# Duplicating the first two chunks of dt and u with engine copies instead of DMAs, and loading B from ScalarE's queue

## The chip, the cores and the metric

The kernel runs on the 8 cores of one Trainium2 chip. Each core computes 2 of the 16 images, alone, with no exchange between cores. The time is the device time of the slowest core in microseconds. The kernel before takes 819.16 us (median of 3 runs, 818.02 to 819.67).

## The reference, cut to what matters

Each image (128 channels, 32 x 32 = 1024 positions) goes through windowed attention with an MLP, then through a two-directional Mamba block, then through a mixture of 8 experts. The change lies in the Mamba block. Per direction:

```
dbc = xs @ x_proj_w.T                       # 1024 tokens; 16 + 16 + 16 columns: dt rank, B, C
dt  = softplus(dbc[:, :16] @ dt_proj_w.T + dt_proj_b)      # 256 channels
dA  = exp(dt[..., None] * A)                # 16 states per channel
dBu = dt[..., None] * B[:, None, :] * xs[..., None]
h_t = dA_t * h_(t-1) + dBu_t                # the scan over the 1024 tokens
y   = sum over states of h * C  +  xs * D
```

## The kernel before, in words

**Tiling.** Tokens lie along a tile's columns, channels on the 128 partitions. 256 channels are 2 blocks (BLK). The scan takes two states at once (SPP = 2): partitions 0 to 63 carry one state and partitions 64 to 127 another, of the same 64 channels. So dt and u (u = dt * xs) are needed in two arrangements per block, called slots 2b and 2b + 1: in slot 2b both halves of the partitions hold channels 0 to 63 of the block, in slot 2b + 1 both hold channels 64 to 127. They are computed once, on 128 partitions, into slot 2b; then three DMAs per chunk rearrange them. A chunk is one direction, one block and one half of the columns (512); there are 8 per image. `double_first` (L428) waits for u of the chunk and issues two DMAs, from the high partitions of slot 2b to the low and to the high partitions of slot 2b + 1. `double_second` (L439) waits until both have landed and issues the third, which overwrites the high partitions of slot 2b with the low ones. Each moves dt and u together.

**The scan.** It has 32 steps per image (2 directions x 2 blocks x 8 pairs of states), with two units each, i = 0 and 1. At step k:

- TensorE spreads a pair of rows of B over the partitions into PSUM (`spread`, L808),
- VectorE multiplies u by it (`product`, L1381: 128x1024, into PSUM), twice,
- ScalarE computes exp(dt * A) (`decays`, L1133: 128x1024), twice,
- VectorE runs the scan instruction (`states`, L1401), twice,
- GpSimd multiplies the states by a row pair of C that a DMA spread (`c_load`, L515; the product is L1617), twice,
- TensorE sums over the states (`sum_states`, L834).

From step 15 on GpSimd takes the second product of every odd step from VectorE (L1607). Its B comes by DMA (`b_load`, L526) into a single buffer, so a load waits for the previous product. In the first 12 steps ScalarE and GpSimd also compute the softplus of chunks 2 to 7 (L1092 to L1109, L1589 to L1598), and GpSimd computes their u (L452). Eight buffers limit how far the engines run apart: 4 for decays (NDA), 6 for states (NHB), 2 for C (NC).

**Before the scan.** Chunks 0 and 1 (direction 0, block 0: what the first step needs) are made by VectorE: softplus (L1355, L1357, L1359) and u (L452) per chunk. Then VectorE takes the remainders of the B and C rows of direction 1 (L1337), and adds the bias to four dt chunks of direction 1 out of PSUM (`raw`, L1347, behind TensorE's L787). The DMAs of chunk 0 go out from SyncE's queue, those of chunk 1 from ScalarE's. The first product on VectorE and the first decay on ScalarE wait for all six.

**Order of the work.** It is written out by hand: one list of stages (PRE for image 0, LAST for image 1, then the scan steps) that each engine runs through, and SyncE's own list. In it, SyncE at step k issues the load of B for step k + 3 (where one is due), the load of C for step k + 2, then a second copy of an earlier chunk, then first copies of a new one (`INPUTS_AT` names the chunks). Each engine and each queue issues strictly in order: what stands behind a waiting instruction waits as well.

Of the kernel before, what the change touches and what calls it, by code (L numbers as in the profile page):

```python
# [14 lines left out]
ACT = mybir.ActivationFunctionType  # L15
# [5 lines left out]
N = SIDE * SIDE  # L21
HALF = 512
HALVES = N // HALF
# [9 lines left out]
DIRS, BLK, STATES, TAPS, RANK = 2, 2, 16, 4, 16  # L33
BC = 2 * STATES
XROWS = 3 * BC + RANK
SPP = 2
CG = C // SPP
SG = BLK * SPP
PAIRS_S = STATES // SPP
STEPS = DIRS * BLK * PAIRS_S  # L40
# [6 lines left out]
THIRDS_AT, POOL_FROM = 10, 15  # L47
# [31 lines left out]
TURNS = [("turn a", 0), ("weigh a", 0), ("turn a", 1), ("scores b", 0), ("weigh a", 1), ("scores b", 1)]  # L79
AFTER = ["softmax b", "turn b", "weigh b", "out", "ln2 centered", "ln2 rstd"]  # L80
PRE = ["project 0", "gates 0", "conv 0", "project 1", "conv 1",
       "convolved 0", "gates 1", "x_proj 0", "dt 0", "convolved 1", "softplus", "x_proj 1", "dt 1", "scan begins"]

LAST = ["convolved 0", "x_proj 0", "dt 0", "convolved 1", "softplus", "x_proj 1", "dt 1", "scan begins"]

IN_ORDER = ["project 0", "gates 0", "project 1", "gates 1"], ["project 0", "gates 0", "gates 1", "project 1"]
POST = ["out_proj", "ln5 centered", "ln5 rstd", "logits", "gate rows"]
# [66 lines left out]
def at_step(k):  # L154

    return k // (BLK * PAIRS_S), k // PAIRS_S % BLK, k % PAIRS_S


def pool_makes(k, i):

    return k % 2 == 1 and k >= POOL_FROM and i == SPP - 1


def pool_products(k):

    return sum(pool_makes(j, SPP - 1) for j in range(k))
# [33 lines left out]
def build(nc, x, w, out):  # L200
    with ExitStack() as ctx:
# [7 lines left out]
        def sem(name, count):  # L209

            s = ctx.enter_context(nc.semaphore(name))
            per[s] = count
            return s

        def signal(s, img, k=0):

            return img * per[s] + k
# [164 lines left out]
        sp_relu, sp_less = sem("sp_relu", SP - BEFORE), sem("sp_less", SP - BEFORE)  # L382
        dt_ready, u_ready = sem("dt_ready", SP), sem("u_ready", SP)
        DUPS = 3 * 16
        dup = [sem(f"dup_{hf}", DIRS * BLK * DUPS) for hf in range(HALVES)]
        bc_stored = sem("bc_stored", 16 * DIRS)
        c_loaded = [sem(f"c_loaded_{i}", 16 * SPP * STEPS // NC) for i in range(NC)]
        b_loaded, ub_pool = sem("b_loaded", 16 * SPP * pool_products(STEPS)), sem("ub_pool", pool_products(STEPS))
# [37 lines left out]
        def double_first(queue, img, k):  # L426

            d, hf, b = at_chunk(k)  # L428
            queue.wait_ge(u_ready, signal(u_ready, img, k + 1))
            cols = slice(HALF * hf, HALF * hf + HALF)  # L430
            before = DUPS * (BLK * d + b)
            if img or d or b:

                queue.wait_ge(dup[hf], signal(dup[hf], img, before))
            own, other = (dt_u[d][:, :, 2 * b + i, cols] for i in range(SPP))
            queue.dma_start(other[0:CG], own[CG:2 * CG]).then_inc(dup[hf], 16)
            queue.dma_start(other[CG:2 * CG], own[CG:2 * CG]).then_inc(dup[hf], 16)

        def double_second(queue, img, k):  # L439

            d, hf, b = at_chunk(k)
            cols = slice(HALF * hf, HALF * hf + HALF)
            queue.wait_ge(dup[hf], signal(dup[hf], img, DUPS * (BLK * d + b) + 32))
            own = dt_u[d][:, :, 2 * b, cols]
            queue.dma_start(own[CG:2 * CG], own[0:CG]).then_inc(dup[hf], 16)

# [16 lines left out]
        def _(sp):  # L463
# [50 lines left out]
                    row = STATES + SPP * pr + j  # L514
                    sp.dma_start(cb[CG * j:CG * j + CG, k % NC, :], bc_dram[img, d, row:row + 1, :].to_broadcast([CG, N])).then_inc(c_loaded[k % NC], 16)  # L515

            def b_load(img, k):

                d, _, pr = at_step(k)
                if k == POOL_FROM:  # L520
                    sp.wait_ge(in_psum, signal(in_psum, img + 1))
                else:
                    sp.wait_ge(ub_pool, signal(ub_pool, img, pool_products(k)))
                for j in range(SPP):
                    row = SPP * pr + j
                    sp.dma_start(b_sb[CG * j:CG * j + CG, :], bc_dram[img, d, row:row + 1, :].to_broadcast([CG, N])).then_inc(b_loaded, 16)  # L526

            for img in range(IMAGES):
                bc_store(img, 0)
                c_load(img, 0)  # L530
                double_first(sp, img, 0)
                double_second(sp, img, 0)
                bc_store(img, 1)
                c_load(img, 1)
                for k in range(STEPS):
                    if k + 3 < STEPS and pool_makes(k + 3, SPP - 1):
                        b_load(img, k + 3)
                    if k + NC < STEPS:
                        c_load(img, k + NC)
                    for c in INPUTS_AT.get(k - 1, ()):  # L540
                        double_second(sp, img, c)
                    for c in INPUTS_AT.get(k, ()):
                        double_first(sp, img, c)
                if img == 0:
                    weights(0, range(EXPERTS))
# [373 lines left out]
        def _(act):  # L919
# [202 lines left out]

            def decays(img, k):
                d, b, pr = at_step(k)
                if pr == 0:
                    for hf in range(HALVES):
                        act.wait_ge(dup[hf], signal(dup[hf], img, DUPS * (BLK * d + b + 1)))
                for i in range(SPP):
                    if unit(k, i) >= NDA:
                        act.wait_ge(h_scanned, signal(h_scanned, img, unit(k, i) - NDA + 1))  # L1130
                    if pool_makes(k, i):
                        act.wait_ge(h_scanned, signal(h_scanned, img, unit(k - 1, i) + 1))
                    act.activation(u_banks(i) if pool_makes(k, i) else da[:, unit(k, i) % NDA, :], dt[d][:, SPP * b + i, :], ACT.Exp,  # L1133
                                   scale=a_neg[:, d, SPP * b + i, pr:pr + 1]).then_inc(da_ready, 1)

            def scan_begins(img, k):
                double_first(act, img, 1)
                double_second(act, img, 1)
                act.wait_ge(a_done, 1)
                decays(img, 0)  # L1140

            def scan(img, k):
                if k == 0:
                    middles(img, 0)
                    middles(img, 1)
                if k < 2 * (SP - BEFORE):
                    for part in ((0, 1) if k % 2 == 0 else (2,)):
                        softplus(img, BEFORE + k // 2, part)
                if k + 1 < STEPS:
                    decays(img, k + 1)  # L1150

            def ln5_centered(img, k):
                squares((0, 2), sq5, cen["ln5"], sqd["ln5"], signal(cen["ln5"], img))
# [29 lines left out]
        def _(dve):  # L1183
# [154 lines left out]
                return stage  # L1338


            def raw(d):

                def stage(img, k):
                    for c in range(CHUNKS):
                        _, hf, b = at_chunk(c)
                        dve.wait_ge(dt_psum, signal(dt_psum, img, CHUNKS * d + c + 1))
                        dve.tensor_scalar(half(dt[d][:, 2 * b, :], hf), ps[:, dt_bank(img, d, c), :], dt_b[:, d, b:b + 1], None,  # L1347
                                          ALU.add).then_inc(sp_raw, 1)
                return stage
# [17 lines left out]
            def product(img, k, i):  # L1367

                d, b, pr = at_step(k)
                if pr == 0 and i == 0:  # L1370
                    for hf in range(HALVES):
                        dve.wait_ge(dup[hf], signal(dup[hf], img, DUPS * (BLK * d + b + 1)))
                if i == 0:
                    dve.wait_ge(b_psum, signal(b_psum, img, k + 1))
                if k == 0:

                    dve.wait_ge(sp_raw, signal(sp_raw, img, SP))
                else:

                    dve.wait_ge(h_scanned, signal(h_scanned, img, unit(k - 1, i) + 1))  # L1380
                dve.tensor_tensor(u_banks(i), u[d][:, SPP * b + i, :], ps[:, B_BANK:B_BANK + HALVES, :].rearrange("p f t -> p (f t)"),  # L1381
                                  ALU.mult).then_inc(ub_ready, 1)
# [103 lines left out]
            def summed(img, j):  # L1486
                hf, e, hbk = at_expert(j)
                if e + hbk == EXPERTS:
# [3 lines left out]
            stages = {"fold head": fold_head, "ln1 rstd": ln1_rstd, "qk": qk, "v": v, "scores a": shifts(0), "softmax a": sums(0),  # L1492
                      "scores b": shifts(2), "softmax b": sums(2), "out": residual, "ln2 rstd": ln2_rstd, "fc2": fc2,
                      "fold mamba": fold_mamba, "ln3 rstd": ln3_rstd, "conv 0": conv(0), "conv 1": conv(1),
                      "x_proj 0": remainders(0), "dt 0": raw(0), "softplus": softpluses, "x_proj 1": remainders(1), "dt 1": raw(1), "scan": scan, "out_proj": out_proj,
                      "ln5 rstd": ln5_rstd, "logits": gate, "gate rows": gate_rows, "hidden": hidden, "summed": summed}
            for name, img, k in SCHEDULE:
                if name in stages:
# [3 lines left out]
        def _(pool):  # L1502
# [71 lines left out]
            def middles(img, k):  # L1574
                for hf in range(HALVES):
# [5 lines left out]
                    for to, rows in ((half(parts[:, 0, :], hf), slice(32, 64)), (mid_b[:, hf, :], slice(64, 96))):  # L1581
                        pool.tensor_tensor(to[rows, :], rest[rows, hf, :], eps[rows, 3:4].to_broadcast([32, HALF]),
                                           ALU.mult).then_inc(mid_ready, 1)

            def log1p(img, k):

                at = k % 2
                pool.wait_ge(sp_less, signal(sp_less, img, k - BEFORE + 1))
                pool.tensor_tensor(sp_t[:, at, :], sp_t[:, at, :], sp_e[:, at, :], ALU.subtract).then_inc(sp_bracket, 1)  # L1589
                pool.wait_ge(sp_bracket, signal(sp_bracket, img, k + 1))  # L1590
                pool.tensor_tensor(sp_t[:, at, :], sp_l[:, at, :], sp_t[:, at, :], ALU.subtract).then_inc(sp_log1p, 1)
# [41 lines left out]
            def hidden(img, i):  # L1633
                if not DVE_WEIGHS(img, i):
# [3 lines left out]
                    if img or i:  # L1638
# [1 line left out]
                    pool.tensor_tensor(hx[i % NX], hx[i % NX], cwb[:, n % NW, :], ALU.mult).then_inc(e_weighted, 1)  # L1640

            stages = {"v": v, "softmax a": softmax_a, "softmax b": softmax_b, "ln3 rstd": ln3_rstd,
                      "x_proj 0": middles, "scan": scan, "hidden": hidden}
            for name, img, k in SCHEDULE:
                if name in stages:
                    stages[name](img, k)
# [62 lines left out]
```

## Time and profile before

| | us |
|---|---|
| time, median of 3 runs | 819.16 (818.02 to 819.67) |
| the profiled execution: its time | 822.78 |
| the profiled execution: span of the slowest core (core 3) | 821.0 |
| spans of the other cores | 807.4 to 818.2 |
| busy: VectorE, TensorE, GpSimd, ScalarE | 607.1, 581.0, 500.9, 370.6 |

The span is from the first to the last instruction of the core. Shares over the whole span say little here, since the stages differ: the attention and the MLPs until 132 us, the preparation of image 0 until 181 us, its scan until 404 us, a part of the experts until 470 us, the preparation of image 1 until 498 us, its scan until 715 us, and the rest of the experts. A row of the timeline gives the start, the busy time, the engine, the line, and in brackets how long the engine sat idle before it and what released it. Consecutive instructions of one group are merged (x2, x3), and a row's time then runs from the start of the first to the end of the last.

### The profile page before, as it was taken

How to read it: one execution, taken by the hardware profiler on the slowest of the kernel's cores; microseconds unless marked ns; L12 is line 12 of the kernel's file. 1: busy time of each engine (PE TensorE's matmuls, PEld its weight loads, DVE VectorE, ACT ScalarE, POOL GpSimd, SP SyncE). 2: the span in 40 equal slices, each digit the busy share in tenths (PEclk: the TensorE clock that was granted, in tenths of full speed). 3: DMA queues.
4: the chain of work that ended last, by engine and by line, in shares of the span. 5: the costliest groups of instructions: out<-in, count | busy, mean ns of one | idle time of the engine just before them, and what ended most of it. 6: DMA issues, size and time to landing. Idle time of an engine off the chain costs nothing. (4 is left out here: it accounts for less than half of the span.)

```text
span 821.0 us, 6134 instructions; the slowest of 8 cores (807.4 to 821.0 us)
## 1 busy us (share of the span) xinstructions
PE 581.0 (71%) x1944; PEld 213.4 (26%) x1944; DVE 607.1 (74%) x510; ACT 370.6 (45%) x487; POOL 500.9 (61%) x279
## 2 busy tenths in 40 slices
PE   6866999945575656556699993666655564699998
PEld 2733543311110111111243331111111111144443
DVE  1498425959999889999548477999979999713443
ACT  3423657738654132342365357755223324153432
POOL 1494001208999988988404824999989989636000
PEclk9889999956767577796799975667568787799999
DMA  8000000141632785545003142443486454402221
GB/s 248 3 1 1 1 1 0 32 109 53 141 89 77 161 185 135 129 108 130 24 0 54 51 102 64 116 115 77 106 195 161 127 131 124 91 26 79 90 74 54
DMA packets 28145, 71.12 MB, mean 87 GB/s; under 512 B 4242, under 2 KB 5538, under 8 KB 28114
## 3 DMA queue, kind: packets, MB, share of 16 engines
q1 hardware_dynamic: 27250, 69.17, 33.5%
q10 hardware_dynamic: 864, 1.57, 0.9%
q8 instruction: 15, 0.25, 0.1%
q14 instruction: 16, 0.13, 0.1%
HBM read 56.50 MB, written 1.64 MB: 71 GB/s over the span
## 5 line engine op out<-in xcount | busy, mean ns | idle before, releaser
L1617 POOL TENSOR_TENSOR arena<-arena 128x1024 f32<-128x1024 f32 x126 | 293.7, 2351 | 72.0 <-DVE arena L1401 56.3
L834 PE MATMUL ps<-arena,sum_w 128*64 128x512 f32 x512 | 189.2, 882 | 113.0 <-POOL arena L1617 112.5
L1401 DVE TENSOR_TENSOR_SCAN arena<-arena,ps 128x1024 f32<-128x1024 f32 x110 | 246.3, 2276 | 1.3
L1133 ACT ACTIVATE arena<-arena,a_neg 128x1024 f32<-128x1024 f32 x110 | 121.9, 1139 | 99.2 <-DMA arena<-arena 55.2
L1381 DVE TENSOR_TENSOR ps<-arena,ps 128x1024 f32<-128x1024 f32 x110 | 129.3, 1215 | 13.9 <-DMA arena<-arena 13.9
L808 PE MATMUL ps<-parts,sel_bc 96*64 96x512 bf16 x256 | 52.4, 498 | 81.6 <-DVE ps L1381 81.6
L834 PEld LDWEIGHTS ps<-arena,sum_w 128*64 128x64 f32 x512 | 42.5, 186 | 220.3 <-POOL arena L1617 154.7
L1640 POOL TENSOR_TENSOR arena<-arena,w_head 128x512 f32<-128x512 f32 x32 | 47.1, 1472 | 57.9 <-DMA w_head<-cw_dram 28.7
L1133 ACT ACTIVATE ps<-arena,a_neg 128x1024 f32<-128x1024 f32 x18 | 20.1, 1118 | 134.4 <-DVE arena L1401 134.4
L1168 ACT ACTIVATE arena<-ps,vec 128x512 f32<-128x512 f32 x64 | 43.8, 687 | 77.9 <-PE ps L891 77.9
L903 PE MATMUL ps<-arena,w 128*128 128x512 f32 x128 | 65.7, 604 | 3.7 <-POOL arena L1640 3.7
L891 PE MATMUL ps<-x_in,w 128*128 128x512 f32 x128 | 64.1, 595 | 0.0
L808 PEld LDWEIGHTS ps<-parts,sel_bc 96*64 96x64 bf16 x256 | 13.8, 132 | 158.4 <-DVE ps L1381 142.6
L1401 DVE TENSOR_TENSOR_SCAN arena<-ps,arena 128x1024 f32<-128x1024 f32 x18 | 41.0, 2277 | 11.1 <-POOL arena L1607 11.0
L1539 POOL TENSOR_TENSOR arena<-arena,head_mask 128x1024 f32<-128x1024 f32 x16 | 31.8, 2024 | 26.8 <-DVE arena L1228 26.8
L1484 DVE TENSOR_TENSOR arena<-arena,w_head 128x512 f32<-128x512 f32 x32 | 22.2, 693 | 32.0 <-ACT arena L1168 32.0
L1572 POOL TENSOR_TENSOR y<-y,arena 128x512 f32<-128x512 f32 x4 | 5.1, 1271 | 61.6 <-DVE arena L1312 61.6
L1607 POOL TENSOR_TENSOR arena<-arena,x_in 128x1024 f32<-128x1024 f32 x18 | 42.3, 2352 | 0.0
L1326 DVE SCALAR_TENSOR_TENSOR arena<-arena,vec 128x1024 f32<-128x1024 f32 x24 | 36.2, 1507 | 0.9
L903 PEld LDWEIGHTS ps<-arena,w 128*128 128x128 f32 x128 | 23.1, 190 | 39.0 <-issue 23.7
L891 PEld LDWEIGHTS ps<-x_in,w 128*128 128x128 f32 x128 | 24.1, 190 | 29.6 <-issue 27.9
L934 ACT ACTIVATE arena<-ps 128x512 f32<-128x512 f32 x16 | 9.6, 597 | 43.5 <-PE ps L576 43.5
(162 smaller groups left out, 765.0 us busy)
## 6 DMA issues: line engine op xcount, KB each, us to landing
arena<-bc_dram SPq DMA_DIRECT2D x128, 256.0 KB, 4.3
arena<-arena SPq DMA_DIRECT2D x42, 256.0 KB, 4.0
x_in<-bc_dram SPq DMA_DIRECT2D x36, 256.0 KB, 4.6
w_head<-cw_dram SPq DMA_DIRECT2D x32, 256.0 KB, 3.2
arena<-arena ACTq DMA_DIRECT2D x6, 256.0 KB, 4.0
x_in<-in_x SPq DMA_DIRECT2D x2, 512.0 KB, 6.8
w<-in_W SPq DMA_DIRECT2D x1, 1024.0 KB
out<-y SPq DMA_DIRECT2D x4, 256.0 KB, 2.9
```

The source lines that it names most:

```text
L808: mm = pe.matmul(ps[CG * j:CG * j + CG, B_BANK + hf, :], sel_bc[:, col:col + 1].to_broadcast([96, CG]), half(parts[:, d, :], hf), start=Tr ...
L834: mm = pe.matmul(ps[CG * i:CG * i + CG, Y_BANK + hf, :], sum_w[:], half(hb[:, unit(k, i) % NHB, :], hf), start=False, stop=(pr == PAIRS_S ...
L891: pe.matmul(ps[:, expert_bank(img, i), :], w1[:, e, 128 * hbk:128 * hbk + 128], half(xm[img], hf), start=True, stop=True).then_inc(e_psum, 1)
L903: pe.matmul(ps[:, ACC[hf], :], w2[:, e, hbk, :], hx[j % NX], start=False, stop=(e + hbk == EXPERTS)).then_inc(e_summed, 1)
L1133: act.activation(u_banks(i) if pool_makes(k, i) else da[:, unit(k, i) % NDA, :], dt[d][:, SPP * b + i, :], ACT.Exp, scale=a_neg[:, d, SPP ...
L1168: act.activation(hx[i % NX], ps[:, expert_bank(img, i), :], ACT.Gelu, bias=b1[:, e, hbk:hbk + 1]).then_inc(e_act, 1)
L1326: ins = dve.scalar_tensor_tensor(dst, src, wk, dst, ALU.mult, ALU.add)
L1381: dve.tensor_tensor(u_banks(i), u[d][:, SPP * b + i, :], ps[:, B_BANK:B_BANK + HALVES, :].rearrange("p f t -> p (f t)"), ALU.mult).then_in ...
L1401: dve.tensor_tensor_scan(hb[:, n % NHB, :], decay, drive, 0.0, ALU.mult, ALU.add).then_inc(h_scanned, 1)
L1607: pool.tensor_tensor(da[:, n % NDA, :], u[d][:, SPP * b + 1, :], b_sb[:], ALU.mult).then_inc(ub_pool, 1)
L1617: pool.tensor_tensor(hb[:, n % NHB, :], hb[:, n % NHB, :], cb[:, k % NC, :], ALU.mult).then_inc(hc_ready, 1)
L1640: pool.tensor_tensor(hx[i % NX], hx[i % NX], cwb[:, n % NW, :], ALU.mult).then_inc(e_weighted, 1)
```

## The change

Chunks 0 and 1 are no longer rearranged by six DMAs but by six copies of 64 partitions x 1024 columns (both chunks at once, dt and u apart):

- dt: three copies on ScalarE at the beginning of its part of the scan; the third waits for the first two, since it overwrites what they read, and for u, which is computed from the old dt.
- u: one on GpSimd and two on VectorE in a new stage "u copies" between "x_proj 1" and "dt 1". VectorE's second waits for its own first and for GpSimd's.
- The first decay waits for the three dt copies, the first product for the three u copies.

The loads of B for GpSimd move from SyncE's queue to ScalarE's: at step k, behind the decays of step k + 1, the load for step k + 2. SyncE's list loses them and the six DMAs, and a second copy now stands ahead of the load of C instead of behind it.

```diff
-       "convolved 0", "gates 1", "x_proj 0", "dt 0", "convolved 1", "softplus", "x_proj 1", "dt 1", "scan begins"]
+       "convolved 0", "gates 1", "x_proj 0", "dt 0", "convolved 1", "softplus", "x_proj 1", "u copies", "dt 1", "scan begins"]
...
             for img in range(IMAGES):
                 bc_store(img, 0)
                 c_load(img, 0)
-                double_first(sp, img, 0)
-                double_second(sp, img, 0)
                 bc_store(img, 1)
                 c_load(img, 1)
                 for k in range(STEPS):
-                    if k + 3 < STEPS and pool_makes(k + 3, SPP - 1):
-                        b_load(img, k + 3)
+                    for c in INPUTS_AT.get(k - 1, ()):
+                        double_second(sp, img, c)
                     if k + NC < STEPS:
                         c_load(img, k + NC)
-                    for c in INPUTS_AT.get(k - 1, ()):
-                        double_second(sp, img, c)
                     for c in INPUTS_AT.get(k, ()):
                         double_first(sp, img, c)
...
+            def b_load(img, k):
+
+                d, _, pr = at_step(k)
+                if k == POOL_FROM:
+                    act.wait_ge(in_psum, signal(in_psum, img + 1))
+                    act.wait_ge(bc_stored, signal(bc_stored, img, 16 * (d + 1)))
+                else:
+                    act.wait_ge(ub_pool, signal(ub_pool, img, pool_products(k)))
+                for j in range(SPP):
+                    row = SPP * pr + j
+                    act.dma_start(b_sb[CG * j:CG * j + CG, :], bc_dram[img, d, row:row + 1, :].to_broadcast([CG, N])).then_inc(b_loaded, 16)
+
             def scan_begins(img, k):
-                double_first(act, img, 1)
-                double_second(act, img, 1)
+                low, high = slice(0, CG), slice(CG, 2 * CG)
+                act.wait_ge(dt_ready, signal(dt_ready, img, HALVES))
+                act.activation(dt[0][low, 1, :], dt[0][high, 0, :], ACT.Copy).then_inc(dt_copied, 1)
+                act.activation(dt[0][high, 1, :], dt[0][high, 0, :], ACT.Copy).then_inc(dt_copied, 1)
+                act.wait_ge(dt_copied, signal(dt_copied, img, 2))
+                act.wait_ge(u_ready, signal(u_ready, img, HALVES))
+                act.activation(dt[0][high, 0, :], dt[0][low, 0, :], ACT.Copy).then_inc(dt_copied, 1)
...
                 if k + 1 < STEPS:
                     decays(img, k + 1)
+                if k + 2 < STEPS and pool_makes(k + 2, SPP - 1):
+                    b_load(img, k + 2)
...
+            def u_copies(img, k):
+
+                low, high = slice(0, CG), slice(CG, 2 * CG)
+                dve.wait_ge(u_ready, signal(u_ready, img, HALVES))
+                dve.tensor_copy(u[0][low, 1, :], u[0][high, 0, :]).then_inc(u_copied, 1)
+                dve.wait_ge(u_copied, signal(u_copied, img, 2))
+                dve.tensor_copy(u[0][high, 0, :], u[0][low, 0, :]).then_inc(u_copied, 1)
...
+            def u_copies(img, k):
+
+                high = slice(CG, 2 * CG)
+                pool.wait_ge(u_ready, signal(u_ready, img, HALVES))
+                pool.tensor_copy(u[0][high, 1, :], u[0][high, 0, :]).then_inc(u_copied, 1)
+                pool.wait_ge(u_copied, signal(u_copied, img, 3))
```

VectorE's instructions between the u of chunk 1 and the first scan instruction, in image 0, before (dup_0 and dup_1 are the semaphores of the six DMAs):

```order
L452 TENSOR_TENSOR arena<-arena 128x512 [waits xc_ready,dt_ready]
L1337 TENSOR_TENSOR arena<-ps,parts 96x512 [waits parts_ready,hi_ready] x2
L1347 TENSOR_SCALAR arena<-ps,vec 128x512 [waits dt_psum] x4
L1381 TENSOR_TENSOR ps<-arena,ps 128x1024 [waits b_psum,sp_raw,dup_1,dup_0]
L1381 TENSOR_TENSOR ps<-arena,ps 128x1024 [waits sp_raw]
L1401 SCALAR_TENSOR_TENSOR arena<-arena,ps 128x1024 [waits da_ready,ub_ready,bc_stored]
```

The same place now (lines are those of the changed kernel):

```order
L453 TENSOR_TENSOR arena<-arena 128x512 [waits xc_ready,dt_ready]
L1344 TENSOR_TENSOR arena<-ps,parts 96x512 [waits parts_ready,hi_ready] x2
L1352 COPY arena<-arena 64x1024 [waits u_ready]
L1354 COPY arena<-arena 64x1024 [waits u_copied]
L1362 TENSOR_SCALAR arena<-ps,vec 128x512 [waits dt_psum] x4
L1398 TENSOR_TENSOR ps<-arena,ps 128x1024 [waits sp_raw,b_psum,u_copied]
L1398 TENSOR_TENSOR ps<-arena,ps 128x1024 [waits sp_raw]
L1418 SCALAR_TENSOR_TENSOR arena<-arena,ps 128x1024 [waits da_ready,ub_ready,bc_stored]
```

Two copies are added ahead of the four bias additions, and the first product's wait for the DMAs became a wait for the copies.

SyncE's queue at steps 13 to 15 of the scan, before, where the last chunks are rearranged (L515 loads C, L526 loads B, L436 and L437 are the first copies of a chunk, L445 its second):

```order
L515 DMA arena<-bc_dram 64x1024 [waits hc_ready]
L515 DMA arena<-bc_dram 64x1024
L445 DMA arena<-arena 64x2x512 [waits dup_0]
L445 DMA arena<-arena 64x2x512 [waits dup_1]
L436 DMA arena<-arena 64x2x512 [waits dup_0,u_ready]
L437 DMA arena<-arena 64x2x512
L526 DMA x_in0<-bc_dram 64x1024 [waits ub_pool]
L526 DMA x_in0<-bc_dram 64x1024
L515 DMA arena<-bc_dram 64x1024 [waits hc_ready,bc_stored]
L515 DMA arena<-bc_dram 64x1024
L445 DMA arena<-arena 64x2x512 [waits dup_0]
L436 DMA arena<-arena 64x2x512 [waits dup_1,u_ready]
```

The same steps now:

```order
L446 DMA arena<-arena 64x2x512 [waits dup_0]
L446 DMA arena<-arena 64x2x512 [waits dup_1]
L516 DMA arena<-bc_dram 64x1024 [waits hc_ready]
L516 DMA arena<-bc_dram 64x1024
L437 DMA arena<-arena 64x2x512 [waits dup_0,u_ready]
L438 DMA arena<-arena 64x2x512
L446 DMA arena<-arena 64x2x512 [waits dup_0]
L516 DMA arena<-bc_dram 64x1024 [waits hc_ready,bc_stored]
L516 DMA arena<-bc_dram 64x1024
L437 DMA arena<-arena 64x2x512 [waits dup_1,u_ready]
L438 DMA arena<-arena 64x2x512
L446 DMA arena<-arena 64x2x512 [waits dup_1]
```

The two loads of B are gone from it, and each second copy stands ahead of the load of C of its step.

## Rows read from the trace of the kernel before

**Rows 1.** Spans of the cores and their granted TensorE clock; the slowest.

```profile
core 3: 821.0 us, clock 0.815
```

**Rows 2.** Busy time by stretch: span, PE, PEld, DVE, ACT, POOL, clock, DMA share, GB/s.

```profile
165.00:181.00 16.00, 7.44 (x12) 2.31 (x12) 7.79 (x13) 2.82 (x6) 0.00 (x0) 0.56 0.62 139
181.00:404.00 223.00, 129.80 (x398) 32.38 (x399) 210.34 (x124) 93.88 (x104) 198.80 (x98) 0.71 0.46 113
```

**Rows 3.** Waits of VectorE: total us, times, longest.

```profile
DVE ps L1381 <- DMA arena<-arena: 13.9, 2, 7.3
...
DVE arena L1401 <- POOL arena L1607: 11.0, 7, 3.8
```

**Rows 4.** Timeline ahead of the first step of image 0: VectorE, TensorE, ScalarE.

```profile
167.27 0.69 DVE L1359 SCALAR_TENSOR_TENSOR arena<-arena 128x512 f32<-128x512 f32 x1
168.00 0.69 DVE L452 TENSOR_TENSOR arena<-arena 128x512 f32<-128x512 f32 x1
168.61 1.28 DVE L1337 TENSOR_TENSOR arena<-ps,parts 96x512 f32<-96x512 f32 x2
...
172.63 0.75 DVE L1347 TENSOR_SCALAR arena<-ps,vec 128x512 f32<-128x512 f32 x1 [0.77 <-PE ps L787]
180.69 2.36 DVE L1381 TENSOR_TENSOR ps<-arena,ps 128x1024 f32<-128x1024 f32 x2 [7.31 <-DMA arena<-arena]
...
166.14 6.45 PE L787 MATMUL ps<-arena,both_t 16*128 16x512 f32 x8 [1.21 <-ACT arena L1067]
...
173.47 0.60 ACTq L445 DMA_DIRECT2D arena<-arena  x1
180.71 2.19 ACT L1133 ACTIVATE arena<-arena,a_neg 128x1024 f32<-128x1024 f32 x2 [13.18 <-DMA arena<-arena]
```

**Rows 5.** Timeline of VectorE ahead of the first step of image 1.

```profile
486.27 0.69 DVE L452 TENSOR_TENSOR arena<-arena 128x512 f32<-128x512 f32 x1
486.88 1.28 DVE L1337 TENSOR_TENSOR arena<-ps,parts 96x512 f32<-96x512 f32 x2
488.07 2.83 DVE L1347 TENSOR_SCALAR arena<-ps,vec 128x512 f32<-128x512 f32 x4
497.51 2.36 DVE L1381 TENSOR_TENSOR ps<-arena,ps 128x1024 f32<-128x1024 f32 x2 [6.61 <-DMA arena<-arena]
```

**Rows 6.** Lines with the nearest prices; three give duration ns min/median/max.

```profile
L1323 DVE TENSOR_SCALAR arena<-arena,vec x8: 807/810/1757, 137.2 to 451.9; 128x1024 f32<-128x1024 f32 x8
...
L1640 POOL TENSOR_TENSOR arena<-arena,w_head x32: 1260/1268/2240, 442.5 to 757.5; 128x512 f32<-128x512 f32 x32
...
L1529 POOL MEMSET mid_b<- x1: 947/947/947, 3.8 to 3.8; 96x1024 bf16 x1
...
L1617 POOL TENSOR_TENSOR arena<-arena 128x1024 f32<-128x1024 f32 x126 | 293.7, 2351 | 72.0 <-DVE arena L1401 56.3
```

**Rows 7.** Timeline at steps 13 to 17 of image 0: SyncE's queue, GpSimd, VectorE.

```profile
283.80 1.31 SPq L445 DMA_DIRECT2D arena<-arena  x2
...
290.76 2.07 SPq L526 DMA_DIRECT2D x_in<-bc_dram  x2
293.34 1.07 SPq L515 DMA_DIRECT2D arena<-bc_dram  x2
...
291.93 4.67 POOL L1617 TENSOR_TENSOR arena<-arena 128x1024 f32<-128x1024 f32 x2
...
300.22 2.36 POOL L1617 TENSOR_TENSOR arena<-arena 128x1024 f32<-128x1024 f32 x1 [3.62 <-DMA arena<-bc_dram]
...
304.91 2.29 DVE L1401 TENSOR_TENSOR_SCAN arena<-ps,arena 128x1024 f32<-128x1024 f32 x1 [1.12 <-POOL arena L1607]
```

**Rows 8.** Late in image 1: last load of B, its product; then B's median landing.

```profile
694.37 1.07 SPq L526 DMA_DIRECT2D x_in<-bc_dram  x2
...
704.29 2.35 POOL L1607 TENSOR_TENSOR arena<-arena,x_in 128x1024 f32<-128x1024 f32 x1
...
x_in<-bc_dram SPq DMA_DIRECT2D x36, 256.0 KB, 4.6
```

More of the change, by code:

```diff
@@ L81 @@
 PRE = ["project 0", "gates 0", "conv 0", "project 1", "conv 1",
-       "convolved 0", "gates 1", "x_proj 0", "dt 0", "convolved 1", "softplus", "x_proj 1", "dt 1", "scan begins"]
-LAST = ["convolved 0", "x_proj 0", "dt 0", "convolved 1", "softplus", "x_proj 1", "dt 1", "scan begins"]
+       "convolved 0", "gates 1", "x_proj 0", "dt 0", "convolved 1", "softplus", "x_proj 1", "u copies", "dt 1", "scan begins"]
+LAST = ["convolved 0", "x_proj 0", "dt 0", "convolved 1", "softplus", "x_proj 1", "u copies", "dt 1", "scan begins"]
 IN_ORDER = ["project 0", "gates 0", "project 1", "gates 1"], ["project 0", "gates 0", "gates 1", "project 1"]
@@ L384, in build @@
         DUPS = 3 * 16
-        dup = [sem(f"dup_{hf}", DIRS * BLK * DUPS) for hf in range(HALVES)]
+        dup = [sem(f"dup_{hf}", (DIRS * BLK - 1) * DUPS) for hf in range(HALVES)]
+        dt_copied, u_copied = sem("dt_copied", 3), sem("u_copied", 3)
         bc_stored = sem("bc_stored", 16 * DIRS)
@@ L430, in double_first @@
             cols = slice(HALF * hf, HALF * hf + HALF)
-            before = DUPS * (BLK * d + b)
-            if img or d or b:
+            before = DUPS * (BLK * d + b - 1)
+            if img or before:
                 queue.wait_ge(dup[hf], signal(dup[hf], img, before))
@@ L442, in double_second @@
             cols = slice(HALF * hf, HALF * hf + HALF)
-            queue.wait_ge(dup[hf], signal(dup[hf], img, DUPS * (BLK * d + b) + 32))
+            queue.wait_ge(dup[hf], signal(dup[hf], img, DUPS * (BLK * d + b - 1) + 32))
             own = dt_u[d][:, :, 2 * b, cols]
@@ L515, in c_load @@
                     sp.dma_start(cb[CG * j:CG * j + CG, k % NC, :], bc_dram[img, d, row:row + 1, :].to_broadcast([CG, N])).then_inc(c_loaded[k % NC], 16)
[L517 to L526, printed above, removed]
             for img in range(IMAGES):
@@ L1124, in decays @@
                 d, b, pr = at_step(k)
-                if pr == 0:
+                if k == 0:
+                    act.wait_ge(dt_copied, signal(dt_copied, img, 3))
+                elif pr == 0:
                     for hf in range(HALVES):
-                        act.wait_ge(dup[hf], signal(dup[hf], img, DUPS * (BLK * d + b + 1)))
+                        act.wait_ge(dup[hf], signal(dup[hf], img, DUPS * (BLK * d + b)))
                 for i in range(SPP):
@@ L1369, in product @@
                 d, b, pr = at_step(k)
-                if pr == 0 and i == 0:
+                if k == 0 and i == 0:
+                    dve.wait_ge(u_copied, signal(u_copied, img, 3))
+                elif pr == 0 and i == 0:
                     for hf in range(HALVES):
-                        dve.wait_ge(dup[hf], signal(dup[hf], img, DUPS * (BLK * d + b + 1)))
+                        dve.wait_ge(dup[hf], signal(dup[hf], img, DUPS * (BLK * d + b)))
                 if i == 0:
@@ L1494, in _ @@
                       "fold mamba": fold_mamba, "ln3 rstd": ln3_rstd, "conv 0": conv(0), "conv 1": conv(1),
-                      "x_proj 0": remainders(0), "dt 0": raw(0), "softplus": softpluses, "x_proj 1": remainders(1), "dt 1": raw(1), "scan": scan, "out_proj": out_proj,
+                      "x_proj 0": remainders(0), "dt 0": raw(0), "softplus": softpluses, "u copies": u_copies, "x_proj 1": remainders(1), "dt 1": raw(1), "scan": scan, "out_proj": out_proj,
                       "ln5 rstd": ln5_rstd, "logits": gate, "gate rows": gate_rows, "hidden": hidden, "summed": summed}
@@ L1642, in _ @@
             stages = {"v": v, "softmax a": softmax_a, "softmax b": softmax_b, "ln3 rstd": ln3_rstd,
-                      "x_proj 0": middles, "scan": scan, "hidden": hidden}
+                      "x_proj 0": middles, "u copies": u_copies, "scan": scan, "hidden": hidden}
             for name, img, k in SCHEDULE:
```

## The prediction

> **What bounds the kernel now.** I read the spans first: core 3 is the slowest [rows 1], and everything below is read on it; the profiled execution took 822.78 us, 1.8 us more than its span and 3.6 us more than the median of 819.16 us. Then the busy time by stretch [rows 2]: in the scan of image 0, 223 us long, VectorE is busy for 210.34 us and GpSimd for 198.80 us, so the scan runs at the rate of these two, while ScalarE works for 93.88 us. In the 16 us ahead of it nothing is at its rate: VectorE 7.79 us, GpSimd none, ScalarE 2.82 us, and the DMAs are the busiest with 0.62. Then VectorE's waits [rows 3]: 13.9 us in two pieces for the DMAs that rearrange dt and u, 11.0 us for GpSimd's product. The first is what the change goes for.
>
> The timeline shows it in place [rows 4]: u of chunk 1 is ready at 168.69 (168.00 + 0.69), VectorE has finished its other work at 173.38 (172.63 + 0.75), and its first product starts at 180.69, after 7.31 us of waiting. ScalarE waits at the same moment, for 13.18 us. The last of the six DMAs was issued at 173.47, since it had to wait for the two ahead of it: two phases, one behind the other. In image 1 VectorE waits 6.61 us, until 497.51 [rows 5]. Everything after follows the first product: GpSimd's first multiplication waits for the first scan instruction, and the last experts wait for the end of the second scan. So a microsecond less in front of a scan is one off the end, if no later step has a fixed time of its own; I see none.
>
> **The copies, image 0.** Removed: the wait of 7.31 us. Added ahead of the first product, in this order:
>
> GpSimd's copy of u starts some 0.1 us after 168.69, as GpSimd has nothing else to do there. The trace has no copy on GpSimd. From above it is bounded by the 128x1024 multiplication of two inputs, 2.35 us; from below by the memset of 96x1024, 0.95 us, which reads nothing [rows 6]. I take 1.65 us, the middle, as one input lies between none and two: it ends at 170.45.
>
> VectorE finishes the remainders at 169.89 [rows 4] and could then make its first copy. The nearest row is the 128x1024 tensor_scalar from SBUF to SBUF: 0.81 us at the least and at the median, but 1.76 us at the most, and GpSimd's multiplication of 512 columns goes from 1.27 to 2.24 us [rows 6]; the long ones of both fall into the same stretch, where the engines work side by side. So I let VectorE's copy begin when GpSimd's ends, at 170.45, and both copies take 0.81 us with 0.1 us for the wait between them: 172.2. If they run side by side, the first copy is hidden and this is 0.8 us less; if a copy takes 1.3 us, it is 1.0 us more.
>
> The Trainium skill has this as a rule (SBUF — State Buffer, section "Who interferes with whom"): VectorE and GpSimd share a pair of ports that one of them holds for a whole instruction, and a float32 copy of VectorE that uses both ports is locked out while GpSimd runs. It speaks against splitting the copies of u between just these two engines. The long rows agree with it; without the rule the sum would be 0.8 us smaller in each image.
>
> Then the four bias additions, 2.83 us when nothing holds them up [rows 5]. TensorE's products for them end at 172.59 (166.14 + 6.45) [rows 4], so they no longer wait for it: they end at 175.0. The first product then starts at 175.0 instead of 180.69: a gain of 5.7 us.
>
> The three dt copies on ScalarE lie beside this. dt is ready at 167.96 (167.27 + 0.69) [rows 4]; ScalarE is free there, and an instruction of 1024 columns takes 1.1 us (2.19 for two) [rows 4]. Two, a wait, and a third end at 171.5, and the first two decays end at 173.8, 1.2 us before the first product and 3.5 us before the first scan instruction, which needs them. Cost nothing; if that cover were gone, each microsecond beyond 3.5 would count once. The stores and loads of B and C that stood behind the DMAs in SyncE's queue only come earlier.
>
> **The copies, image 1.** u is ready at 486.96 [rows 5]; GpSimd's copy ends at 488.7, VectorE's two at 490.4, the additions at 493.25, against 497.51: 4.3 us. Together 10.0 us.
>
> Bounds of this term: GpSimd's copy at 0.95 or 2.35 us moves each image by 0.7 us, the overlap by 0.8 us, longer copies by 1.0 us. From 6.6 us to 13.0 us.
>
> **The queues.** At steps 13 to 16 of image 0 GpSimd is the later of the two, and waits 3.62 us for a load of C [rows 7]. That load was issued at 293.34, right behind the two loads of B (290.76, issues of 2.07 us), and landed only at 300.22. Now B goes out of the other queue, but a second copy stands ahead of C in this one and waits for its first copies to land, so C is issued hardly earlier, at about 293, with less ahead of it. What it can bring VectorE at once is the wait of 1.12 us behind it [rows 7]. The next load of C, on the other hand, now waits for the second copy of the last chunk, and I expect it about when it is needed. The second copies themselves get out up to 2 us earlier than at 283.80; VectorE did not wait for them before, since its waits for such DMAs are the two of the beginning alone [rows 3], so this is worth nothing. I take 1.0 us of gain for both images. Bounds: all of the waits at this place, some 2.5 us over both images, won; or a load of C late by 0.75 us in each image, 1.5 us lost.
>
> The moved loads of B keep their time. A load waits for the previous product of GpSimd, as before, and in addition now for the decays of the next step, which depend on scans that are over by then. ScalarE then spends 1.07 us on the two issues [rows 8]; behind them stand decays that are needed more than one step later, and ScalarE is busy for 42% of the scan. Cost nothing; without that cover it would be 1.07 us for each of 9 loads in each image.
>
> **Sum.** 5.7 + 4.3 + 1.0 = 11.0 us. The profiled execution would take 811.8 us instead of 822.78; on the median, 819.16 - 11.0 = 808.2 us.
>
> **Rivals.**
>
> *The copies cost more.* VectorE waits for GpSimd's copy and then for its own at the upper bounds: 6.6 us gained there, plus 1.0. 811.6 us. For it: the long rows of rows 6. Against it: each needs its extreme.
>
> *The gain is given back in the queue.* SyncE now has to wait for the landing of first copies before it loads C. At steps 3, 5, 13, 14 and 15 that can make C late, and GpSimd, which sets the pace there, pays. Before, the copy at 283.80 had already landed its first phase; in the new order a load of C follows it at about 285 and is needed at 291.93; with the 6.9 us that the load of 293.34 took to land, nothing is to spare [rows 7]. Some 1.5 us at two steps of each image is 6 us: 814.2 us.
>
> *Slower: B comes late.* Place: GpSimd's product of odd steps, 8 per image with a load behind a previous product. The last one is issued from 694.37 on, in two parts that take 4.6 us to land (median), and is used at 704.29 [rows 8], so there are some 4.8 us to spare. If ScalarE came to the issue one step late, about 6.4 us, each load would be 1.6 us late: 16 x 1.6 = 26 us, and the time 834 us. It decides against the forecast from a lateness of 5.5 us per load on. Against it: the decays ahead of it wait for nothing that late.
>
> *Nothing comes through.* If what sets the end had its own time, for instance GpSimd's or the loads', the wait would move to the first GpSimd product, where 3.8 us are spent already [rows 3]. 819 us. Against it: GpSimd does nothing before the first scan instruction.
>
> **Chances.** Forecast 0.70; dearer copies 0.12; given back in the queue 0.10; B late 0.04; nothing 0.04. The range for 8 times in 10 reaches from 804.0 (the copies near their lower bounds with the queue's 2.5 us) to 813.0 (with the dearer copies and a small loss in the queue). About 1.6 us (0.2%) is what a measurement of this kernel can tell from no change. Faster by more: 0.92; within: 0.03; slower by more: 0.05.
>
> **What would show it.** VectorE's wait for DMAs at its first product is gone in both images. The first product starts 6.3 us after the u of chunk 1 is ready in either image (175.0 - 168.69), where it was 12.0 and 10.55 us. VectorE's first copy ends after GpSimd's. ScalarE's first decay stands ahead of the first product. The wait of GpSimd for C at step 16 is shorter, and no wait for B appears. The forecast is wrong if GpSimd waits longer for C at the steps of rows 7 than the 3.62 us it waits now, or if the first product waits for dt.

## The result

The changed kernel takes 809.53 us (median of 4 runs, 808.54 to 812.39), the kernel before 819.29 us (818.02 to 819.67, 4 runs with those shown ahead): a ratio of 0.9889, 95% interval 0.9862 to 0.9916, or 9.8 us less. The forecast was 808.2 us, 11.0 us less, with a range of 804.0 to 813.0.

The profiled execution took 809.6 us; its slowest core is now core 5. The page of the changed kernel, its span and the groups that answer to rows 2 and 3 (columns: line, engine, operation, count, busy us and mean ns, idle us before them and its main releaser):

```profile
span 807.7 us, 6132 instructions; the slowest of 8 cores (801.0 to 807.7 us)
...
L1418 DVE TENSOR_TENSOR_SCAN arena<-arena,ps 128x1024 f32<-128x1024 f32 x110 | 246.1, 2272 | 1.3
...
L1398 DVE TENSOR_TENSOR ps<-arena,ps 128x1024 f32<-128x1024 f32 x110 | 129.2, 1213 | 0.3
...
L1418 DVE TENSOR_TENSOR_SCAN arena<-ps,arena 128x1024 f32<-128x1024 f32 x18 | 40.9, 2272 | 12.2 <-POOL arena L1631 8.2
```

VectorE's product, which waited 13.9 us for DMAs [rows 3], now has 0.3 us of idle time in front of all 110 instances. The waits for GpSimd's product stay. The timeline ahead of the first step of image 0, which answers to rows 4, on core 5:

```profile
165.68 0.69 DVE L453 TENSOR_TENSOR arena<-arena 128x512 f32<-128x512 f32 x1
166.29 1.28 DVE L1344 TENSOR_TENSOR arena<-ps,parts 96x512 f32<-96x512 f32 x2
167.60 0.69 DVE L1352 COPY arena<-arena 64x1024 f32<-64x1024 f32 x1
168.32 0.69 DVE L1354 COPY arena<-arena 64x1024 f32<-64x1024 f32 x1
169.04 2.73 DVE L1362 TENSOR_SCALAR arena<-ps,vec 128x512 f32<-128x512 f32 x4
171.90 2.36 DVE L1398 TENSOR_TENSOR ps<-arena,ps 128x1024 f32<-128x1024 f32 x2
...
166.43 1.03 POOL L1606 COPY arena<-arena 64x1024 f32<-64x1024 f32 x1 [7.73 <-DVE arena L453]
...
165.68 1.06 ACT L1139 ACTIVATE arena<-arena 64x1024 f32<-64x1024 f32 x1 [0.46 <-DVE arena L1374]
166.76 1.05 ACT L1140 ACTIVATE arena<-arena 64x1024 f32<-64x1024 f32 x1
167.84 1.06 ACT L1143 ACTIVATE arena<-arena 64x1024 f32<-64x1024 f32 x1
168.99 2.19 ACT L1121 ACTIVATE arena<-arena,a_neg 128x1024 f32<-128x1024 f32 x2
```

From the end of u (166.37) to the first product (171.90) it is 5.53 us, all of it VectorE's own work: two remainders, two copies, four bias additions. GpSimd's copy is over (167.46) before VectorE's first begins (167.60). ScalarE's three copies and first decay are ready long before the first scan instruction at 174.17.

**Where the time went, over all cores.** One core's waits do not tell what the slowest of eight will do, so I read the same moments off the timeline of each core, in every kernel: the end of u of chunk 1, the start of the first product, and the start of the last multiplication by C, which VectorE does, in each image. Means over the 8 cores in us; "u to product" is what the copies replace, "its scan" runs from the first product to that multiplication, "from u" is from the end of u in image 0 to the end of the span:

| kernel | u to product, image 0 | its scan | u to product, image 1 | its scan | from u to the end |
|---|---|---|---|---|---|
| before | 11.14 | 213.72 | 10.15 | 212.38 | 647.0 |
| changed | 5.53 | 213.66 | 5.53 | 212.64 | 637.6 |

The copies bring 5.61 + 4.62 = 10.2 us; the scans are what they were. The gain at the end is 9.8 us by the medians and 9.4 us by "from u", which agrees with the copies' 10.2 us within the scatter of such numbers (1.4 us, see below).

On the two chips of the experiments that follow, most executions, the kernel before's too, spent up to 18 us more ahead of u, on cores whose mean granted clock was about 0.80 instead of 0.82, so absolute times are compared only within a job there.

### The profile page after: what moved, and what is told of

It reads as the page before. It is cut to its first block and busy times, and to the rows that moved or that the text cites. A ratio compares the mean times of both kernels' runs of the same rounds, so it can differ in the third digit from the quotient of the medians.

```text
span 807.7 us, 6132 instructions; the slowest of 8 cores (801.0 to 807.7 us)
## 1 busy us (share of the span) xinstructions
PE 575.7 (71%) x1944; PEld 211.5 (26%) x1944; DVE 609.5 (75%) x514; ACT 378.2 (47%) x493; POOL 503.1 (62%) x281
## 5 line engine op out<-in xcount | busy, mean ns | idle before, releaser
L794 PEld LDWEIGHTS ps<-parts,sel_bc 96*64 96x64 bf16 x256 | 13.7, 131 | 151.3 <-DVE ps L1398 137.3
```

The source lines that it names most:

```text
L794: mm = pe.matmul(ps[CG * j:CG * j + CG, B_BANK + hf, :], sel_bc[:, col:col + 1].to_broadcast([96, CG]), half(parts[:, d, :], hf), start=Tr ...
```

## The experiments

They ran in two jobs of four kernels, each job on a chip of its own. The stretches from u on are compared among all. In the first job the kernel before took 833.71 us (median of 11), in the second 833.19 us (median of 17). The table has for each kernel by how much its median is below that of the kernel before in its job; the same difference by those cores alone whose mean granted clock was 0.81 or more (the mean of their spans, over all executions); the means over the cores as above, and GpSimd's mean wait for C at steps 16 and 17 (image 0 / image 1), which the next sections use; the rows of "before" and "changed" are from the profiled executions of the result:

| kernel | median, us | less than before | less, cores at 0.81 or more | u to product, images 0 / 1 | scans, images 0 / 1 | from u to the end | wait for C, step 16 | step 17 |
|---|---|---|---|---|---|---|---|---|
| before | | | | 11.14 / 10.15 | 213.7 / 212.4 | 647.0 | 3.19 / 2.34 | 0 / 0 |
| changed | | | | 5.53 / 5.53 | 213.7 / 212.6 | 637.6 | 2.54 / 2.30 | 1.25 / 0.97 |
| 1 copies only | 823.63 | 10.1 | 10.5 | 5.53 / 5.53 | 212.9 / 212.3 | 635.6 | 2.85 / 2.15 | 0 / 0 |
| 2 queues only | 833.55 | 0.2 | 0.2 | 10.37 / 10.68 | 212.6 / 212.9 | 647.0 | 2.21 / 2.10 | 0.76 / 0.90 |
| 3 second behind | 824.00 | 9.7 | 10.3 | 5.53 / 5.53 | 212.5 / 212.3 | 635.1 | 2.44 / 2.27 | 0 / 0 |
| 4 two additions moved | 820.57 | 13.1 | 11.7 | 4.40 / 4.22 | 212.6 / 212.4 | 633.7 | 2.11 / 2.13 | 1.19 / 0.82 |
| 5 changed again | 823.58 | 9.6 | 9.1 | 5.53 / 5.53 | 213.2 / 212.5 | 636.2 | 2.33 / 2.15 | 1.29 / 0.92 |
| 6 side by side | 824.96 | 8.2 | 7.5 | 6.42 / 6.43 | 212.8 / 212.4 | 637.8 | 2.02 / 2.20 | 1.38 / 0.83 |
| 7 padded | 834.15 | -1.0 | -2.7 | 11.29 / 11.29 | 212.7 / 212.6 | 647.9 | 2.14 / 2.40 | 1.25 / 0.87 |
| 8 both edits | 819.65 | 13.5 | 12.4 | 4.31 / 4.22 | 212.3 / 212.3 | 632.5 | 2.16 / 2.33 | 0 / 0 |

Two runs of the same kernel (changed, changed again) differ by 1.4 us in "from u to the end" and by 0.4 us in a scan, which is what a single profile can tell there.

### 1. The copies alone

```diff
                 for k in range(STEPS):
+                    if k + 3 < STEPS and pool_makes(k + 3, SPP - 1):
+                        b_load(img, k + 3)
+                    if k + NC < STEPS:
+                        c_load(img, k + NC)
                     for c in INPUTS_AT.get(k - 1, ()):
                         double_second(sp, img, c)
-                    if k + NC < STEPS:
-                        c_load(img, k + NC)
...
-                if k + 2 < STEPS and pool_makes(k + 2, SPP - 1):
-                    b_load(img, k + 2)
```

(against the changed kernel; the second part is in ScalarE's scan, so the loads of B leave its queue again)

> The kernel before with the engine copies alone: B stays in SyncE's queue and the second copies of a chunk stay behind the load of C. My theory: the whole gain of the change comes from the copies (5.6 us in image 0 and 4.6 us in image 1, mean over the cores from u of chunk 1 ready to the first product), so 809 us, and both kernels of the change differ by less than 1 us. Rival: the moved queues contributed, then this is 811 us or more. Second rival: the moved queues cost something (the wait for C at step 17 that the change brought, 1.2 us mean), then it is 808 us.

Measured: 10.1 us less than before. The changed kernel gains 9.6 us in the second job, on the other chip, and 9.8 us in the result. So the copies alone are the whole gain. The second rival, that the moved queues cost something, can't be told from nothing: the difference is 0.5 us, across two chips.

### 2. The queues alone

```diff
-                    if k + 3 < STEPS and pool_makes(k + 3, SPP - 1):
-                        b_load(img, k + 3)
+                    for c in INPUTS_AT.get(k - 1, ()):
+                        double_second(sp, img, c)
                     if k + NC < STEPS:
                         c_load(img, k + NC)
-                    for c in INPUTS_AT.get(k - 1, ()):
-                        double_second(sp, img, c)
...
+                if k + 2 < STEPS and pool_makes(k + 2, SPP - 1):
+                    b_load(img, k + 2)
```

(against the kernel before, the second hunk in ScalarE's scan)

> The other part alone: B in ScalarE's queue and the second copies ahead of the load of C, with chunks 0 and 1 still rearranged by the six DMAs. My theory: no gain, 819 us within 1 us; GpSimd's wait for C at step 16 of image 0 shrinks by 0.6 us and one of about 1.2 us at step 17 appears. Rival (the forecast's term): 818 us, 1.0 us faster.

Measured: 0.2 us less than before, and 647.0 us from u to the end, as before. The wait for C at step 16 of image 0 is 1.0 us shorter (3.19 to 2.21) and one of 0.76 us at step 17 has come. The forecast's 1.0 us isn't there.

### 3. The second copies behind the load of C again

```diff
+                    if k + NC < STEPS:
+                        c_load(img, k + NC)
                     for c in INPUTS_AT.get(k - 1, ()):
                         double_second(sp, img, c)
-                    if k + NC < STEPS:
-                        c_load(img, k + NC)
```

> The changed kernel with the second copies put back behind the load of C of their step; B stays in ScalarE's queue. My theory: the load of C for step 17 waited for the landing of the last chunk's first copies, and C for step 16 for those of the chunk before; with both ahead again GpSimd waits less than 1 us at step 16 and not at step 17, VectorE's wait at its product of step 17 (2.9 us on the slowest core of the change) falls to under 1 us, and the time is 807 us. Rival: the landing of C is set by the bytes in flight, not by the order; then the wait moves but stays, 809.5 us.

Measured: 9.7 us less than before, the same as the changed kernel, and not the 12 us that I had expected. The order explains step 17: in the six runs with the second copies ahead of C (changed, twice, and 2, 4, 6 and 7) GpSimd waits 0.8 to 1.4 us there, and in the others not. The queue of the changed kernel shows why, on core 5:

```profile
286.82 0.63 SPq L437 DMA_DIRECT2D arena<-arena  x1
287.49 0.63 SPq L438 DMA_DIRECT2D arena<-arena  x1
292.93 0.59 SPq L446 DMA_DIRECT2D arena<-arena  x1
293.56 35.76 SPq L516 DMA_DIRECT2D arena<-bc_dram  x14
```

SyncE stands from 288.1 to 292.93 for the first copies to land, and only then issues C. But step 16 did not do what I had expected: GpSimd's wait is 2.44 us, not under 1 us, and VectorE's idle time at step 17 is 1.85 us in image 0 as the mean of the cores (2.01 and 1.76 us in the two runs of the changed kernel), not under 1 us. Here C was issued as soon as it could be (core 1 of this experiment: SyncE's queue, then GpSimd):

```profile
298.61 0.59 SPq L437 DMA_DIRECT2D arena<-arena  x1
299.25 0.59 SPq L438 DMA_DIRECT2D arena<-arena  x1
300.50 1.48 SPq L516 DMA_DIRECT2D arena<-bc_dram  x2
...
309.07 2.36 POOL L1641 TENSOR_TENSOR arena<-arena 128x1024 f32<-128x1024 f32 x1 [2.79 <-DMA arena<-bc_dram]
```

GpSimd could use it 8.6 us after its issue began. The two first copies were issued right ahead of it, and B went out of the other queue. Over all cores and both images the load of C for step 16, from its first issue to the landing of its second part, took 8.0 us here and 5.5 us in the changed kernel, but it was issued 0.07 us after its buffer was free, and there 2.6 us after. What the earlier issue won, the longer landing took back. So at step 16 the wait is for what is in flight, not for the place in the queue: my theory for it fell, and the rival holds there. Which of the transfers is the costly one was not tried.

### 4. Two of the four bias additions moved to ScalarE

```diff
-                    for c in range(CHUNKS):
+                    for c in range(BLK * d, CHUNKS):
                         _, hf, b = at_chunk(c)
                         dve.wait_ge(dt_psum, signal(dt_psum, img, CHUNKS * d + c + 1))
...
                 act.wait_ge(a_done, 1)
                 decays(img, 0)
+                for c in range(BLK):
+                    _, hf, b = at_chunk(c)
+                    act.wait_ge(dt_psum, signal(dt_psum, img, CHUNKS + c + 1))
+                    act.activation(half(dt[1][:, 2 * b, :], hf), ps[:, dt_bank(img, 1, c), :], ACT.Identity,
+                                   bias=dt_b[:, 1, b:b + 1]).then_inc(sp_raw, 1)
```

(not shown: a semaphore of its own for VectorE's two additions)

> The changed kernel with two of the four bias additions that stand between the copies and the first product (chunks 4 and 5) moved to ScalarE, behind its first two decays. My theory: what is left between u of chunk 1 and the first product is VectorE's own work, 5.53 us; two additions less are 1.36 us less in each image, so 4.2 us there and 806.8 us in all. Rival: ScalarE's extra 1.2 us make the first or second decay late or hold the softplus of the next chunks, and GpSimd gives it back: 809 us.

Measured: 13.1 us less than before, against 10.1 and 9.7 us of experiments 1 and 3 in the same job, and 4.4 and 4.2 us from u to the first product. The shorter way from u to the product is worth 2.4 us more in both images together; by the medians it is 3.1 to 3.4 us, by the cores at 0.81 or more 1.2 to 1.4 us. The theory holds within that scatter, and the scans, at 212.6 and 212.4 us, show nothing given back by ScalarE. What was left of the gap was VectorE's own work; with two additions less, VectorE waits 0.8 us for TensorE in image 0 on two of the eight cores (4.99 and 4.94 us there, 4.21 us on the others).

### 5. The changed kernel again

> The changed kernel unchanged, for its time on the same chip and in the same rounds as the next three. About 9.8 us faster than the kernel before, whatever the chip's absolute time.

Measured: 9.6 us less than before, ratio 0.9885 (95% interval 0.9844 to 0.9926).

### 6. VectorE's copies ahead of its remainders

```diff
-       "convolved 0", "gates 1", "x_proj 0", "dt 0", "convolved 1", "softplus", "x_proj 1", "u copies", "dt 1", "scan begins"]
+       "convolved 0", "gates 1", "x_proj 0", "dt 0", "convolved 1", "softplus", "u copies", "x_proj 1", "dt 1", "scan begins"]
```

(and LAST likewise)

> The changed kernel with VectorE's two copies ahead of its two remainders instead of behind, so that its first copy meets GpSimd's copy in time. If the two engines hold a pair of ports in turn (the forecast's reason to let one wait for the other), one of the two copies reads about 1.7 us instead of 0.69 or 1.03, and u of chunk 1 to first product is 6.6 us. If they run beside each other, the copies keep 0.69 and 1.03 us and it is 6.0 us. In the changed kernel it is 5.53 us, as GpSimd's copy ends before VectorE's first begins.

Measured: 6.42 us from u to the first product, between the two expectations and nearer to that of the lock. The timeline of VectorE and GpSimd, core 6:

```profile
183.04 0.69 DVE L453 TENSOR_TENSOR arena<-arena 128x512 f32<-128x512 f32 x1
183.77 0.69 DVE L1352 COPY arena<-arena 64x1024 f32<-64x1024 f32 x1
183.80 1.56 POOL L1606 COPY arena<-arena 64x1024 f32<-64x1024 f32 x1 [8.54 <-DVE arena L453]
...
185.39 0.69 DVE L1354 COPY arena<-arena 64x1024 f32<-64x1024 f32 x1 [0.93 <-POOL arena L1606]
```

VectorE's copy began 0.03 us earlier and kept its 0.69 us; GpSimd's went from 1.03 to 1.56 us, on all eight cores. The two overlapped for 0.66 us and GpSimd lost 0.53 us of them. So the engines do hinder each other, and here GpSimd, which came second, pays; the amount is smaller than the whole copy that I had put down. The opposite order, VectorE second, was not run. In the changed kernel the two copies never meet, on any core. The Trainium skill (SBUF — State Buffer, "Who interferes with whom") has the second one to issue blocked until the first is through; this pair agrees with it, except that the delay is 0.13 us less than the overlap.

### 7. Padded

```diff
                 dve.tensor_copy(u[0][high, 0, :], u[0][low, 0, :]).then_inc(u_copied, 1)
+                for n in range(8):
+                    dve.tensor_copy(hb[low, 1, :], u[0][low, 0, :]).then_inc(padded, 1)
+                    dve.wait_ge(padded, signal(padded, img, n + 1))
```

> The changed kernel with eight more copies of 64x1024 on VectorE between the u copies and the bias additions, about 0.72 us each, 5.8 us in each image; nothing reads what they write. My theory: a microsecond ahead of the first product is one at the end, so 11.5 us slower than the changed kernel. Rival: a part is absorbed by the scan (GpSimd's or the loads' own time), then 8 us or less.

VectorE on core 1:

```profile
187.10 5.72 DVE L1357 COPY arena<-arena 64x1024 f32<-64x1024 f32 x8
192.86 2.73 DVE L1366 TENSOR_SCALAR arena<-ps,vec 128x512 f32<-128x512 f32 x4
195.72 2.36 DVE L1402 TENSOR_TENSOR ps<-arena,ps 128x1024 f32<-128x1024 f32 x2
```

Measured: 5.76 us more from u to the first product in each image, 11.5 us together, and 11.6 us more from u to the end than in experiment 5; by the medians 10.6 us more. The rival's 8 us or less is out, and within the scatter of such numbers all of it reaches the end.

### 8. Experiments 3 and 4 together

> Engine copies, B in ScalarE's queue, the second copies of a chunk behind the load of C, and two of the four bias additions on ScalarE: the two edits of the third and fourth experiment together. u of chunk 1 to first product 4.2 us, no wait for C at step 17. 13.5 us faster than the kernel before, 3.5 us faster than the changed one. Rival: the wait for C at step 17 was worth nothing at the end, then 13 us.

Measured: 13.5 us less than before, ratio 0.9835 (95% interval 0.9808 to 0.9861), 3.9 us less than the changed kernel. VectorE and ScalarE on core 3:

```profile
185.29 0.69 DVE L1362 COPY arena<-arena 64x1024 f32<-64x1024 f32 x1
186.01 0.69 DVE L1364 COPY arena<-arena 64x1024 f32<-64x1024 f32 x1
186.69 2.19 ACT L1126 ACTIVATE arena<-arena,a_neg 128x1024 f32<-128x1024 f32 x2
186.73 1.41 DVE L1372 TENSOR_SCALAR arena<-ps,vec 128x512 f32<-128x512 f32 x2
188.28 2.36 DVE L1408 TENSOR_TENSOR ps<-arena,ps 128x1024 f32<-128x1024 f32 x2
188.79 1.24 ACT L1154 ACTIVATE arena<-ps,vec 128x512 f32<-128x512 f32 x2
190.54 4.46 DVE L1428 TENSOR_TENSOR_SCAN arena<-arena,ps 128x1024 f32<-128x1024 f32 x2
```

It beats both kernels. The two moved additions (L1154) lie beside the first products. Against experiment 4 the order of the queue brings 13.5 - 13.1 = 0.4 us, across two chips, which I can't tell from nothing.

## Why the prediction came out

**That the gap in front of the scan sets the end: right.** It was read from one row, the 7.31 and 6.61 us in which VectorE waited for DMAs [rows 4, 5]. Experiment 1 gives the whole gain with the copies alone, experiment 7 gives it back one for one, and experiment 4 wins more in the same place.

**The size of the copies' term: right in sum, but by luck, as two errors cancel.** I had 10.0 us; the mean over the cores is 10.2 us. The prices were too high: GpSimd's copy takes 1.03 us where I took 1.65, VectorE's 0.69 us where I took 0.81, and the first of VectorE's waits for nothing where I let it begin 0.56 us late (170.45 for 169.89). From u to the product it is 5.53 us, not 6.3. That is worth 1.5 us more in both images, and on core 3 the term is 12.00 - 5.53 + 10.55 - 5.53 = 11.5 us. But core 3 was the slowest partly because its DMA phases were long: the mean of the cores before was 11.14 and 10.15 us, against its 12.00 and 10.55. The change takes out this spread together with the wait, and another core is then the slowest. So a term that is read on the slowest core overstates what the slowest of the changed kernel gains, here by 1.3 us.

**ScalarE's copies hidden: right.** They end at 168.90 and the first two decays at 171.18, ahead of the product at 171.90 and the scan instruction at 174.17.

**The moved loads of B at nothing: right.** GpSimd has no wait for B in the changed kernel. The one wait of VectorE that its profile puts down to a decay, 3.78 us on core 5 at 589.41, is for GpSimd's product: that product ended at the same moment, at 589.38, and the decay needed there had been done at 583.35.

**The queues, 1.0 us: this step failed.** It came from the single wait of 3.62 us for C at step 16 and VectorE's 1.12 us behind it [rows 7], which I expected to go by taking B out of the queue ahead of C. I had the load for step 17 arriving "about when it is needed"; it arrives about a microsecond after. That new wait of GpSimd at step 17, and VectorE's at step 19 behind it, in image 0 of the changed kernel, core 5:

```profile
299.39 4.65 POOL L1641 TENSOR_TENSOR arena<-arena 128x1024 f32<-128x1024 f32 x2 [0.97 <-DMA arena<-bc_dram]
...
309.30 2.29 DVE L1418 TENSOR_TENSOR_SCAN arena<-ps,arena 128x1024 f32<-128x1024 f32 x1 [0.74 <-POOL arena L1631]
```

VectorE's idle time, summed from the timelines as the mean of the cores and for both images together, splits by the two halves of the edit. At step 17 it is 4.0 to 4.3 us with B in SyncE's queue (before, 1) and 3.1 to 3.8 us with B in ScalarE's (all others). At step 19 it is 0.2 to 0.4 us with the second copies behind C (before, 1, 3, 8) and 0.7 to 1.1 us with them ahead (all others). Over the whole scans it is 13.7 us before and 13.9 us in the changed kernel. So moving B won something over half a microsecond, and the new order took it back. The prediction's own sign of this, a longer wait for C at these steps, is there: 3.79 us over both steps against 3.19 us in image 0 as means of the cores, and 3.70 + 0.97 us on the slowest core, where before it was 3.62 us. It is the mechanism of the rival "given back in the queue", at a much smaller price than its 3 us in each image.

**The lock between the engines.** The case in which I let one copy wait for the other did not occur, as GpSimd's copy is shorter than the remainders ahead of VectorE's: VectorE's first copy does end after GpSimd's, as forecast, but not for the forecast's reason. Where the two meet (experiment 6, VectorE first) it costs 0.5 us of GpSimd's time, not a whole copy.

## What to carry to other kernels

Two dependent DMA phases in front of a long serial stage left it idle for 6 to 8 us here, although they moved only six times 256 KB; the same moves as copies, on three engines that had nothing better to do at that moment, cost 1.4 us of the one that mattered. When a term is a wait for DMAs, read it on every core: the fix here took out its spread over the cores as well, and another core was then the slowest. Where a queue issues in order, a DMA that waits for another's landing should not stand ahead of a load with a deadline; but first see whether the load is late for its place or for what is in flight.

## What the hardware showed that I had not expected

- GpSimd's copy of 64x1024 float32 takes 1.03 us, less than half of its two-input multiplication of 1024 columns (2.35 us [rows 6]).
- VectorE's copy of 64x1024 from one half of the partitions to the other takes 0.69 us, ScalarE's 1.06 us.
- A copy of GpSimd that begins 0.03 us behind one of VectorE of 0.69 us takes 1.56 us; VectorE's is not longer.
- A load of C (two issues of 256 KB) took 8.0 us to land, as the mean of 16, behind two copies of 256 KB in its queue and beside a load of B in the other (experiment 3, step 16); the one of step 15 in the same kernel took 5.0 us.
